# Layer 2's round trips through DRAM issued by GpSimd in place of SP

**Profile.** How to read it: one execution, slowest core, us unless ns; L and a number is a source line. 1 busy time by engine, 2 the same in 40 slices (tenths; PEclk the granted TensorE clock), 3 DMA queues, 4 the chain that set the end, 5 groups by cost and what they waited for, 6 DMA issues and landing times.

```text
span 22193.4 us, 260798 instructions
## 1 busy us (share of the span) xinstructions
PE 14474.6 (65%) x105344; PEld 8482.7 (38%) x105344; DVE 9084.9 (41%) x10394; ACT 6100.1 (27%) x12350; POOL 357.2 (2%) x72
## 2 busy tenths in 40 slices
PE   5666666666666666666666666666666666666664
PEld 2433333334333333343333333433333333333332
DVE  3434434444344344443443444434434444344443
ACT  1222222222222222222232222222322222223222
POOL 0000000000000000000000000000000000000000
PEclk8777787777777777777777777787777777777777
DMA  3544544445445444454454444544444445444443
GB/s 71 105 98 97 108 95 104 97 99 107 96 98 106 96 103 99 97 109 95 99 105 97 102 99 96 110 95 99 103 100 102 99 94 111 93 101 101 100 104 81
DMA packets 2650916, 2204.34 MB, mean 99 GB/s; under 512 B 1264320, under 2 KB 2542159, under 8 KB 2559415
## 3 DMA queue, kind: packets, MB, share of 16 engines
q1 hardware_dynamic: 2649998, 2189.40, 46.3%
HBM read 1335.69 MB, written 719.30 MB: 93 GB/s over the span
## 4 chain that ended last, share of the span: by engine, by line
PE 48%; DMA 20%; DVE 12%; ACT 8%; SPq 6%; issue 5%; ACTq 0%; DVEq 0%
PE PS L1069 20%; DMA work<-zs 5%; PE PS L1248 3%; ACT cut L497 3%; DMA cut<-frm 3%; PE PS L1296 3%; PE PS L1297 3%; PE PS L1298 3%; PE PS L1267 3%; PE PS L1306 3%; PE PS L1282 3%; DMA out_dram<-work 2%; PE PS L1284 2%; PE PS L1160 2%; DMA ys<-fcb 2%
## 5 line engine op out<-in xcount | busy, mean ns | idle before, releaser
L1069 PE MATMUL PS<-cut,t_toep 128*111 128x416 f32 x7680 | 4427.6, 742 | 177.8 <-DMA cut<-frm 177.8
L1069 PEld LDWEIGHTS PS<-cut,t_toep 128*111 128x111 f32 x7680 | 1442.5, 189 | 2961.8 <-issue 2761.6
L1267 PE MATMUL PS<-work,mix_w 128*64 128x68 f32 x16384 | 1091.3, 302 | 1383.3 <-DMA work<-zs 1383.3
L497 ACT ACTIVATE work<-PS 96x504 f32<-96x504 f32 (+4 forms) x1920 | 1008.7, 555 | 2840.0 <-PE PS L1298 2039.2
L971 DVE TENSOR_TENSOR x<-x,PS 128x256 f32<-128x256 f32 x1024 | 385.9, 419 | 3384.0 <-PE PS L1284 3384.0
L1267 PEld LDWEIGHTS PS<-work,mix_w 128*64 128x64 f32 x16384 | 1032.1, 178 | 1420.0 <-issue 1337.3
L497 ACT ACTIVATE fcb<-PS 128x476 f32<-128x476 f32 (+2 forms) x896 | 610.0, 681 | 3438.5 <-PE PS L1267 2129.1
L984 DVE SCALAR_TENSOR_TENSOR x<-work,t_live,x 128x2048 f32<-128x2048 f32 x128 | 301.0, 2352 | 2945.3 <-DMA work<-y2s 2945.3
L1248 PE MATMUL PS<-work,t_dft 128*128 128x469 f32 (+1 forms) x1280 | 806.0, 800 | 922.7 <-DVE work L956 922.7
L497 ACT ACTIVATE cut<-PS 32x112 f32<-32x112 f32 (+1 forms) x2560 | 986.5, 385 | 1068.7 <-PE PS L1132 1001.0
L611 ACT ACTIVATE work<-x,bsmall 128x64 f32<-128x64 f32 x3072 | 1059.8, 427 | 248.5 <-DVE bsmall L929 248.5
(11 more groups left out here) (164 smaller groups left out, 20027.6 us busy)
## 6 DMA issues: line engine op xcount, KB each, us to landing
work<-zs SPq DMA_DIRECT2D x256, 1139.0 KB, 12.5
work<-xs SPq DMA_DIRECT2D x128, 1408.0 KB, 6.9
ys<-fcb SPq DMA_DIRECT2D x256, 578.0 KB, 6.5
y2s<-work SPq DMA_DIRECT2D x128, 1056.0 KB, 5.5
raw<-x_dram SPq DMA_DIRECT2D x1024, 128.0 KB, 2.8
cut<-frm SPq DMA_DIRECT2D x256, 512.0 KB, 7.8
frm<-pd SPq DMA_DIRECT2D x512, 256.0 KB, 7.7
cut<-rnd SPq DMA_DIRECT2D x512, 256.0 KB, 9.9
```

The lines of the kernel that those rows point to most:

```text
L497: return nc.scalar.activation(o, i, ACT.Copy)
L1069: ins = mm(bank(j, 0, CM, 0, (XS, 32), (1, XS)), view(tab["toep"], CM * e, (1, CM)), view(cut, 1 + 64 * 32 * j + 2 * e, (64, 32), (3, XS)) ...
L1267: ins = mm(o, l, row(r_), start=j == 0 and m == 0, stop=m == len(terms) - 1 and n1 > 0, skip_group_check=True)
```

**Old kernel.**

- median of 3 runs: 22208.35 us (22198.12 to 22211.62)
- profiled execution: 22195.26 us, span 22193.4 us
- TensorE, matrix products: 14474.6 us, 65%
- VectorE: 9084.9 us, 41%
- ScalarE: 6100.1 us, 27%
- GpSimd: 357.2 us, 2%, 72 instructions
- chain that ended last: TensorE 48%, DMA 20%, VectorE 12%, ScalarE 8%, SP's queue 6%, issue 5%
- V2 from xs, 1408 KB: 128 transfers, median 6.9 us from issue to landing
- y2s from work, 1056 KB: 128 transfers, median 5.5 us
- xs from work, 512 KB each: 256 transfers, median 5.0 us
- work from y2s, 512 KB each: 256 transfers, median 6.0 us

**Computes.**

```
x = x + layer0(_gn(x))                       # attend, cut, encode, decode, place
x = x + irfftn(conv3x3(rfftn(_gn(x))))       # layer 1, complex weights and bias
def _L2_conv_ref(x, K):                      # layer 2
    y = conv_general_dilated(x, Kw, (1, 1), padding=1)   # 16 -> 16 channels, 3 x 3
    m = (arange(64) < 63)
    return y * m[:, None] * m[None, :]       # last row and column are 0
x = x + _L2_conv_ref(_gn(x), K)
x = x + layer3(_gn(x))                       # sign gates from two einsums
```

**Modification.** GpSimd issues the transfers of the two functions; the waits and the access patterns are the same. SP's sequence loses both calls. GpSimd's loop is set out anew: the product for group 0 comes first, then for each group the four round trips of its two halves and the product for the next group.

```diff
@@ SP
-            def half_columns(t):
-                sp.wait_ge(on["b_xn_ready"], t * per["b_xn_ready"] + 2)
...
-            def half_back(t):
...
                     half_mixed(t)
-                    half_columns(t)
                     if second:
                         layer0_rec(a)
-                    half_back(t)
                     if second:
                         layer0_rec_norms(a)
                         layer0_digit(a)
@@ GpSimd
-            with pool.Fori(0, groups) as a:
+            def half_columns(t):
+                pool.wait_ge(on["b_xn_ready"], t * per["b_xn_ready"] + 2)
+                passed(pool)
+                pool.wait_ge(on["b_xn_rest"], t * per["b_xn_rest"] + 2)
+                passed(pool)
+                for h in range(2):
+                    pool.dma_start(flat(xs, (C + 8 * h) * XL, (C * XL, 64), (1, 8 * XL)), rows(work, 64 * h, 64 * h + 64, XNB, (1, 8 * XL))).then_inc(on["xn2_stored"], 16)
+                pool.wait_ge(on["xn2_stored"], t * per["xn2_stored"] + per["xn2_stored"])
+                passed(pool)
+                pool.dma_start(view(work, V2, (XL, WB), (1, XL)), flat(xs, 0, (XL, 128), (6 * C * XL, WB), (1, XL))).then_inc(on["v2_loaded"], 16)
+            def half_back(t):
+                pool.wait_ge(on["conv2_copied"], t * per["conv2_copied"] + per["conv2_copied"])
+                passed(pool)
+                pool.wait_ge(on["edge_cleared"], t * per["edge_cleared"] + 1)
+                passed(pool)
+                pool.dma_start(flat(y2s, 0, (XL, 96), (6 * C * XL, WB), (1, XL)), rows(work, 0, 96, Y2O, (XL, WB), (1, XL))).then_inc(on["y2_stored"], 16)
+                pool.wait_ge(on["y2_stored"], t * per["y2_stored"] + per["y2_stored"])
+                passed(pool)
+                for h in range(2):
+                    pool.dma_start(rows(work, 64 * h, 64 * h + 64, 0, (1, 8 * XL)), flat(y2s, 8 * h * XL, (C * XL, 64), (1, 8 * XL))).then_inc(on["y2_loaded"], 16)
+            def layer0_wrx(a):
                 pool.wait_ge(on["rec_norms_loaded"], a * per["rec_norms_loaded"] + per["rec_norms_loaded"])
                 pool.wait_ge(on["rec_loaded"], a * per["rec_loaded"] + per["rec_loaded"])
...
+            def turn(g, a):
+                for i in range(2):
+                    t = g * 2 + i if isinstance(g, int) else pool.snap(g * 2 + i)
+                    half_columns(t)
+                    half_back(t)
+                if a is not None:
+                    layer0_wrx(a)
```

More of the change, by code:

```diff
@@ L492, in _ @@
                 nc.gpsimd.tensor_tensor(w, w, view(cut, RBX, (1, 2048)), ALU.mult).then_inc(on["wrx_normed"], 1)
+            def turn(g, a):
[5 more added lines that the diff above has]
+                    layer0_wrx(a)
+            layer0_wrx(0)
+            if groups > 1:
+                with pool.Fori(0, groups - 1) as g:
+                    turn(g, pool.snap(g + 1))
+            turn(groups - 1, None)
         @block.scalar
```

**Outcome.** Slower: a run takes 0.86% more time than it did.

The kernel took 22398.94 us (22393.83 to 22407.56, 4 runs), against 22209.99 us before (4 runs): a ratio of 1.0086 with a 95% interval of 1.0068 to 1.0103, 189 us or 2.95 us per group slower. The profiled execution has a span of 22394.8 us, at the same mean granted clock of 0.78.

A forecast was written before the change was run, and what follows sets the result against it. TensorE's layer 0 convolution paces first halves, a chain across engines second halves. Second half 6.2 us plus first half 1.0 us: 7.2 us in 64 groups, 461 us, plus some 10 us: 22,680 us, between 22,320 and 23,250 us.

The forecast's parts named there:

- Where the path lies: Second half: y2s round trip all on the chain, xs with 0.3 us slack; first half: 7.5 us and 2.1 us slack.
- Failed step 1: GpSimd issuing four transfers in place of SP: a quarter more per round trip, 3.1 us on y2s, 3.4 us on xs.
- Failed step 2: First half of each group: y2s's 3.1 us less 2.1 us free before TensorE's convolution ends leaves 1.0 us.
- Failed step 3: SP's queue: freeing it wins little, as nothing in the chain waits for the reconstruction loads; no gain was counted.
- The strongest way to the other side: GpSimd issues as fast as SP, second half's xs load escapes contention: 1 us less per group, 22,145 us; faster: chance 0.07.

**Why the prediction was right in direction and wrong in size.**

**Outright: the kernel became slower because GpSimd issues the four dependent transfers later than SP does, and two of them start moving later.** With the same order of all other loads but SP as the issuer, the kernel took 22134.89 us; with GpSimd, 22398.94 us: 264 us, 4.1 us in each of 64 groups. The order itself, which the change brings about by emptying SP's queue, gives back 72 us (22206.48 us to 22134.89 us with SP issuing everything in that order). This is how the slowdown splits, and the sum of the two is no check of them.

Each group goes through in two halves. In both, layer 2 stores its input (xs), loads it as windows, convolves it, stores the result (y2s) and loads that back for the update of x.

**Where the path lies: right.** The prediction put the y2s round trip whole on the path of the second half, the xs round trip at 0.3 us of slack there, and 7.5 us and 2.1 us of slack in the first half. After the change TensorE waits for xs in the second half. The first half took 172.6 us on the mean, against 173.0 us with SP in the same order: GpSimd's issue costs nothing there. (It was 171.4 us in the kernel before; that rise comes with the order.)

**Failed step 1: the price of GpSimd's issue.** The prediction took a quarter of each round trip, 3.1 us for y2s and 3.4 us for xs. Measured against SP in the same order: 2.06 us and 2.46 us. Little of it is a share of the moving. About half, 2.1 us of the 4.5, is a gap between the wait's end and the issue: 0.5 to 0.6 us on GpSimd at each of the four issues, 0.05 to 0.12 us on SP. Every fifth half has 1.4 us ahead of the y2s store, which adds 0.16 us on the mean and is counted in. Some 0.26 us are two more counted waits in GpSimd's code. The rest, about 2.1 us, is that three of the four steps land later. GpSimd is occupied 1.13 us by the load of windows (1408 KB in 1 KB pieces) and 0.94 us by the store of y2s (1056 KB). They land 0.8 us later than SP's (7.5 against 6.7 us, 6.3 against 5.5 us), because they start later: the first packet leaves 1.84 and 1.52 us after the issue, SP's 1.04 and 0.85 us. From there the packets take 5.13 and 4.43 us, SP's 5.17 and 4.30 us. Only the packets of the xs store, 8 KB each on both queues, start alike and take longer, 5.33 against 4.76 us. The Trainium skill (DMA: Bandwidth & Descriptors, Latency and other measured facts) gives a first byte after about 1 us from GpSimd and about 0.6 us from SP. In these two transfers the first packets come later than that on both, 0.8 and 0.7 us apart; the measurement decides.

**Failed step 2: the first half's remainder, which follows from step 1.** 1.0 us was forecast there, from 3.1 us against 2.1 us of slack. With 2.06 us for y2s, the slack takes it all.

With both mended, the second half pays 1.5 us for xs (2.46 less 0.99 us of slack, which the new order had widened) and 2.06 us for y2s, 3.5 us of the 4.3 us by which that half is longer than with SP in the same order. Of the rest, 0.2 us is in layer 2's products and 0.4 us behind layer 3's norm.

**Failed step 3: that the freed queue "wins little", since nothing in the chain waits for those loads.** It wins 72 us, 1.1 us per group. No link of the chain names the loads, but two ways into layer 3's gate products on TensorE felt them, and both were late.

- The digit's store, which the chain does name, ran while the norm loads were landing: 2.66 us in place of 1.60. TensorE's products on the digit began 13.2 us after layer 2's update in the kernel before, 12.2 us with SP in the new order. They also took 0.7 us less there, at a mean granted clock of 0.70 of full speed against 0.58 in one half of each kernel.
- GpSimd's product waits for the norm loads. In the kernel before it ran beside VectorE's normalising instruction, which took 5.94 us in place of 1.76.

The gate's products began 19.4 us after the update in the kernel before, when TensorE came free; VectorE was ready for them at 18.9 us. With SP in the new order they began at 17.6 us. Holding only the product back in the changed kernel, with the loads and the digit's transfers left early, moved them from 18.1 to 18.7 us and made the kernel 55 us slower by the medians (22454.35 us), 29 us by the profiled executions. So the order wins because it frees both ways; by that measure, freeing the digit's alone would have left much of the loss. Of the 1.75 us won at the gate, 0.9 us per group are left, by the traces, at the end of the next first half.

The Trainium skill (SBUF — State Buffer, Who interferes with whom) says that a VectorE instruction with two SBUF inputs contends with a GpSimd instruction that reads SBUF, and that issue order decides who blocks. The traces agree: the instructions that were stretched beside the product (5.94 us, and 4.19 us for one of 0.19) have two such inputs, while a reciprocal with one kept its 0.35 us. Two inputs are not the only condition: with GpSimd issuing and SP's loads held at their old times, a VectorE instruction with one SBUF input (TENSOR_SCALAR) took 2.56 us beside the product in place of 0.55.

**The strongest way to the other side** rested on GpSimd issuing as fast as SP, and on xs being loaded 1 us faster once the reconstruction loads come earlier. The first didn't hold. Of the second, with SP issuing, 0.46 us were there (7.24 to 6.78 us).

**What the change got for free.** A GpSimd transfer that meets SP's loads is far slower. With GpSimd issuing, but SP's loads held at their old times, the kernel took 23023.94 us, 625 us above the change: the y2s load took 11.98 us from its issue to the update where the same load takes 7.41 us in first halves, with no load of SP beside it. With only y2s on GpSimd and the reconstruction loads late, the norm loads met the y2s store, 10.34 us against 6.98 us, and the kernel took 22481.89 us. The kernel before, where SP issues both, had 7.47 us for that y2s load, as the norm loads stood behind it in one queue. The Trainium skill (DMA: Bandwidth & Descriptors, Queues, rings and completion order) says that each DMA engine goes round-robin between the queue rows it has work for, packet by packet. The traces agree in part. In the first of these two kernels packets of both queues run side by side for 5 us of one such load. In the second the store's first packet leaves 4.73 us after its issue, 1.52 us in the change, and then its packets take 4.62 us, 4.43 us in the change: there GpSimd's transfer waited to start more than it shared.

**Left open:** why every fifth half has the longer gap ahead of the y2s store (with only y2s on GpSimd it is every thirteenth), how the order's 72 us divide between the digit's transfers and the product, why the packets of the xs store take 0.6 us longer on GpSimd's queue, and how much of the 264 us is GpSimd and how much a second queue as such. No run issued the transfers from a third engine.

**What to carry to other kernels.**

Before a chain of dependent transfers is moved to another engine, count the waits in it: GpSimd cost 2.1 to 2.5 us per store-and-load here, about half of it in gaps before the issue, a third before the first packet, little in the moving. A share of the transfer's time is the wrong way to estimate it. A move to another queue also takes away the order between transfers: look at what will run beside them. A transfer that no link of the chain names can still slow one that stands in it. And emptying a queue can be worth having without the move: with SP issuing everything, only reordered, the kernel was 0.34% faster (ratio 0.9966, 0.9952 to 0.9979).

**What the runs showed of the hardware.**

- GpSimd issued a transfer 0.5 to 0.6 us after the wait that released it, and 1.4 us ahead of one store in every fifth half; SP 0.05 to 0.12 us.
- A load of 1408 KB in 1 KB pieces went as 1408 packets of 1 KB when SP issued it and as 352 of 4 KB when GpSimd did. The first left 1.04 and 1.84 us after the issue; the packets took 5.2 and 5.1 us.
- A product of 4.5 us on GpSimd held up a 0.19 us VectorE instruction for 4 us; where VectorE's instruction had begun first, the product took 5.61 us. An instruction with one SBUF input (TENSOR_SCALAR, 0.55 us) took 2.56 us beside it.
- One megabyte in two transfers, timed from the second one's issue: loaded by GpSimd it took 6.96 us alone and 11.10 us beside loads that SP began to issue 1 us earlier; on SP's queue, ahead of those loads, it took 6.92 us.
